# Last cross-attention of a fused block: the first norm tile's transposes behind the query product, and the last two passes' transposes inside the dense product

### What does this kernel compute?

```python
features_n = rmsnorm(features, fn_w)
Q = rmsnorm(einsum(text, Wq) + Wq_b, qn_w)
K = rmsnorm(einsum(features_n, Wk) + Wk_b, kn_w)
attended = softmax(Q @ K.T * scale) @ features_n        # x = x + attended
...
x = layernorm(x)                                        # input of the clustered layer
dots = softmax(x @ centroids.T / 0.1)                   # "similarity"
hits = dots > 0.01
out = where(any(hits, axis=1)[:, None] & any(hits, axis=0)[assignments][None, :],
            x @ weight.T + bias, 0)                     # "dense"
```

### Which lines change?

In pass 3 PE runs the transposes of norm tile 0 behind the query product and behind a key transpose, where they stood before the query product. The similarity of tile 0 moves behind `attend(1)` and `k_product(7)`. ScalarE and VectorE follow: in pass 3 the key squares and `k_read` stand behind the exponentials or the row maximum, the normalisation of tile 0 behind them, and the copies of the transposed norm behind the key's. The two passes behind the loop are written out. In each, `p_transpose` stands in the dense product ahead of its last slice, and the norm's transposes stand behind the scores (first) or two slices into the dense product (second). In the last dense product but one, the norm's transposes stand behind three slices instead of two.

```diff
@@ -1251,7 +1251,7 @@
                     scores(b)
                 if 0 <= a:
                     q_transpose(a)
-                if 0 <= c:
+                if 0 < c:
                     norm_transpose(c)
                 q_proj(p, b)
                 if p == 0:
@@ -1262,7 +1262,9 @@
                     k_transpose(p + 2)
                 if p < 3:
                     norm6_transpose(5 + p)
-                if 0 <= c:
+                if p == 3:
+                    norm_transpose(0)
+                if 0 < c:
                     similarity(c)
                 if 0 < b:
                     attend(b)
@@ -1270,22 +1272,31 @@
                     if p == 0:
                         pe.wait_ge(FS["x_add"], 3 * NT)
                     k_product(p + 4)
+                if p == 3:
+                    similarity(0)
                 if b == 0:
                     attend(0)
                 if 0 <= d:
                     dense(d)
-            for p in range(NT, NT + 2):
-                scores(p - 2)
-                if p == NT:
-                    q_transpose(NT - 1)
-                dense(p - 4)
-                norm_transpose(p - 3)
-                p_transpose(p - 2)
-                attend(p - 2)
-                similarity(p - 3)
-            dense(NT - 2, 0, 2)
+            scores(NT - 2)
+            norm_transpose(NT - 3)
+            q_transpose(NT - 1)
+            dense(NT - 4, 0, 3)
+            p_transpose(NT - 2)
+            dense(NT - 4, 3, KT)
+            attend(NT - 2)
+            similarity(NT - 3)
+            scores(NT - 1)
+            dense(NT - 3, 0, 2)
+            norm_transpose(NT - 2)
+            dense(NT - 3, 2, 3)
+            p_transpose(NT - 1)
+            dense(NT - 3, 3, KT)
+            attend(NT - 1)
+            similarity(NT - 2)
+            dense(NT - 2, 0, 3)
             norm_transpose(NT - 1)
-            dense(NT - 2, 2, KT)
+            dense(NT - 2, 3, KT)
             similarity(NT - 1)
             dense(NT - 1, 0, 2)
             pe.wait_ge(C3["hits"], NT)
@@ -1750,19 +1761,24 @@
                 a, b, c = p - 1, p - 2, p - 3
                 if p == 0:
                     hidden_hi(FF[2], NT - 1)
-                if 0 <= c < NT:
+                if 0 < c < NT:
                     ln_norm_act(7, c)
-                if 1 <= p < 5:
+                if 1 <= p < 5 and p != 3:
                     k_squares(p + 3)
                 if 0 <= a < NT:
                     qT_hi(a)
                 if 0 <= b < NT:
                     exps(b)
-                if 0 <= c < NT:
+                if p == 3:
+                    k_squares(p + 3)
+                    ln_norm_act(7, 0)
+                if 0 < c < NT:
                     ln_hi(next_ln, c)
-                if 0 <= a < NT:
+                if 0 <= b < NT and p in (3, NT):
+                    pT_hi(b)
+                if 0 <= a < NT and p != 3:
                     f_hi(a)
-                if 0 <= b < NT:
+                if 0 <= b < NT and p not in (3, NT):
                     pT_hi(b)
                 if p == 0:
                     act.wait_ge(FS["gate_a"], 3 * NT)
@@ -1770,6 +1786,9 @@
                     kT_hi(3)
                 if 2 <= p < 6:
                     kT_hi(p + 2)
+                if p == 3:
+                    ln_hi(next_ln, 0)
+                    f_hi(a)
                 if p < 3:
                     ln_hi(6, 5 + p)
                 if p < NT:
@@ -2338,12 +2357,14 @@
                     stats_after(FF[2], 6, NT - 1)
                     dve.wait_ge(FS["hid_tr"], 3 * NT)
                     link(V.memset(s_sb[:, 0:P], 0.0))
-                if 1 <= p < 5:
+                if 1 <= p < 5 and p != 3:
                     k_read(p + 3)
                 if 0 <= d - 1 < NT - 1:
                     keep(d - 1)
                 if 0 <= b < NT:
                     row_max(b)
+                if p == 3:
+                    k_read(p + 3)
                 if 0 <= a < NT:
                     mean_square("q", a, 8, 0)
                     qT_lo(a)
@@ -2365,6 +2386,8 @@
                     kT_lo(3)
                 if 2 <= p < 6:
                     kT_lo(p + 2)
+                if p == 3:
+                    ln_lo(next_ln, 0)
                 if p < 3:
                     ln_lo(6, 5 + p)
                 if 0 <= c < NT and p < NT:
```

### What did one profiled run look like?

How to read it: one execution, slowest core, us unless ns; L and a number is a source line. 1 busy time by engine, 2 the same in 40 slices (tenths; PEclk the granted TensorE clock), 3 DMA queues, 4 the chain that set the end, 5 groups by cost and what they waited for, 6 DMA issues and landing times.

```text
span 1547.6 us, 27826 instructions
## 1 busy us (share of the span) xinstructions
PE 1498.1 (97%) x9676; PEld 1320.0 (85%) x9676; DVE 1004.9 (65%) x2474; ACT 819.7 (53%) x2862; POOL 380.8 (25%) x389
## 2 busy tenths in 40 slices
PE   8999999999999999989999999999999999889997
PEld 7999999999989998877888888888888887777785
DVE  7556556655665568866655666665666688798775
ACT  4456455544554455436565656556556563555542
POOL 5102010201021011223232323232232331543420
PEclk9999999999999999999999999999999999999998
DMA  5100100100010101010101010101010110111001
GB/s 212 35 28 28 42 28 28 46 25 28 28 55 5 48 19 52 29 41 28 42 28 42 29 42 28 42 28 42 28 44 27 36 55 8 39 39 59 27 8 58
DMA packets 14767, 60.21 MB, mean 39 GB/s; under 512 B 2100, under 2 KB 3508, under 8 KB 9640
## 3 DMA queue, kind: packets, MB, share of 16 engines
q1 hardware_dynamic: 14632, 58.46, 10.8%
HBM read 56.36 MB, written 2.10 MB: 38 GB/s over the span
## 4 chain that ended last, share of the span: by engine, by line
PE 59%; issue 26%; DVE 8%; POOL 4%; ACT 3%; DMA 0%; SPq 0%; POOLq 0%; DVEq 0%; ACTq 0%
PE psY L904 14%; PE psQ L823 11%; PE psKV L845 8%; PE psSO L792 3%; PE psSO L891 2%; PE psTP L855 2%; PE psSO L793 2%; PE psQ L808 2%; POOL wo L505 1%; PE psTP L875 1%; PE psQ L1189 1%; PE psQ L748 1%; PE psTP L808 1%; PE psKV L1235 1%; PE psSO L1218 1%
## 5 line engine op out<-in xcount | busy, mean ns | idle before, releaser
L904 PE MATMUL psY<-wo,oT 128*128 128x512 f32 x1536 | 384.8, 399 | 0.9 <-POOL wo L505 0.3
L904 PEld LDWEIGHTS psY<-wo,oT 128*128 128x128 f32 x1536 | 278.2, 188 | 64.9 <-POOL wo L505 2.3
L505 POOL TENSOR_TENSOR wo<-stage_o,wo 128x512 fp32r<-128x512 f32 x68 | 87.3, 1314 | 306.9 <-ACT wo L1334 306.9
L1334 ACT ACTIVATE pT<-psTP 128x512 fp32r<-128x512 f32 (+1 forms) x128 | 62.9, 491 | 162.2 <-PE psTP L875 162.2
L614 POOL TENSOR_TENSOR rms<-ms_eps,minus_half 128x5 f32<-128x5 f32 x64 | 74.8, 1168 | 281.3 <-DVE ms_eps L1975 278.8
L1426 ACT ACTIVATE prob<-wide,neg_mx 128x128 f32<-128x128 f32 x256 | 99.8, 391 | 82.1 <-DVE neg_mx L1962 82.1
L1423 ACT ACTIVATE prob<-s_sb,neg_mx 128x64 f32<-128x64 f32 x256 | 86.0, 337 | 94.0 <-DVE neg_mx L1962 94.0
L1807 DVE TENSOR_TENSOR pT<-psTP,pT 128x512 fp32r<-128x512 f32 (+1 forms) x128 | 71.3, 557 | 75.7 <-ACT pT L1334 74.6
L1807 DVE TENSOR_TENSOR v<-psKV,v 128x128 fp32r<-128x128 f32 x64 | 18.7, 292 | 140.4 <-ACT v L1334 140.4
L845 PEld LDWEIGHTS psKV<-wkv,arena 128*128 128x128 f32 x768 | 99.8, 190 | 9.1 <-DVE kT L1999 4.7
L845 PE MATMUL psKV<-wkv,arena 128*128 128x256 f32 x768 | 103.4, 284 | 1.3 <-DVE kT L1999 1.3
(11 more groups left out here) (332 smaller groups left out, 3439.6 us busy)
## 6 DMA issues: line engine op xcount, KB each, us to landing
stage_o<-in_wo SPq DMA_DIRECT2D x16, 1024.0 KB, 4.8
stage_q<-in_wq SPq DMA_DIRECT2D x15, 1024.0 KB, 5.2
stage_kv<-in_wkv SPq DMA_DIRECT2D x12, 512.0 KB, 3.6
stage_q<-in_ctx SPq DMA_DIRECT2D x16, 256.0 KB, 2.9
stage_o<-in_ctxT SPq DMA_DIRECT2D x2, 1024.0 KB, 4.9
stage_q<-in_base SPq DMA_DIRECT2D x2, 1024.0 KB, 5.0
out<-x_res SPq DMA_DIRECT2D x8, 256.0 KB, 2.3
stage_q<-in_wq SPq DMA_DIRECT2D x4, 256.0 KB, 6.4
```

What stands on the lines that cost most here:

```text
L505: g.tensor_tensor(dst[LO], stage, dst[HI].bitcast(f32), ALU.subtract).then_inc(ld[done or what + "_lo"], 1)
L904: m = mm(psY[:], oT[:, ol, h, :], wo[:, wl, h, :], start=h == 0 and i == 0, stop=h == HQ - 1 and i == 2)
L1334: copy = lambda o, i: nc.scalar.activation(o, i, ACT.Copy)
```

### How long did it take before?

| quantity | value |
| --- | --- |
| time, median of 3 | 1549.55 us (1549.09 to 1551.36) |
| profiled execution | 1549.7 us, span 1547.6 us |
| PE busy over the span | 1498.1 us, 97% |
| granted PE clock over the span | 0.991 |
| granted PE clock, 1433.50 to 1457.00 us | 0.93 |
| granted PE clock, 1457 to 1468 and 1468 to 1480 us | 1.00 |
| granted PE clock, 1509 to 1520 and 1520 to 1529 us | 0.84 |
| first 9 matmuls of a query product (chain) | 3.65 us in pass 3, 2.07 us in later passes |
| 12 matmuls of a similarity (chain) | 2.29 and 2.56 us in the passes behind the loop, 1.43 us in pass 3 |

### What was predicted before the run?

The prediction took PE, with three waits and the lowered clock after each, to bound the kernel. It summed 4.3 us gained behind the loop and in the tail, less 3.1 lost in pass 3, to 1.2 us faster: 1548.4 us, range 1544.8 to 1551.6.

### What happened to the run time?

Run time stayed within half a per cent, down by 0.2%.

The changed kernel takes 1547.33 us (median of 20 runs, 1544.77 to 1549.79), the kernel before 1550.88 us on the same chips (20 runs). One run of the kernel before took 5038.06 us and is left out of the ratio. The ratio is 0.998, 95% interval 0.9973 to 0.9987. By the ratio that is 3.1 us faster, between 2.0 and 4.2; the two medians lie 3.55 us apart. The forecast was 1548.4 us and 1.2 us faster.

What follows compares the result with a forecast made beforehand.

Steps and rivals of the forecast that it cites:

- 1.7 us up to the end of the first attention product: First pass behind the loop: most of the 1.79 us wait goes, about 0.3 stays; with the clock, 1.7 us gained.
- 2.3 us to the second: Second pass behind the loop: 1.50 us wait, slow similarity and scores go, less a wait of about 0.7: 2.3 us gained.
- 0.3 us in the tail: After the second attention product behind the loop: the tail brings 0.3 us of gain.
- the slow similarity and scores: Second pass behind the loop: similarity and scores slowed by the lower clock, 0.86 and 0.4 us, go.
- a new wait of 0.7: Second pass behind the loop: a wait of about 0.7 us for the probabilities is taken off the gain.
- that of 0.3 us in the first pass: First pass behind the loop: about 0.3 us of wait stays because exponentials and copies finish just in time.
- PE would then idle 2.1 us in pass 4: Ahead of pass 4's norm transposes: PE idles 2.1 us because tile 1's add stands behind the maximum of similarity 0.
- The early probabilities' transpose: Pass 3: the probabilities' transpose, behind nine query matmuls, comes about 1.4 us too soon.
- 0.3 us lost by the later add: Pass 3: add at 1459.5 us instead of 1458.60, pass 4 norm transposes at about 1463.4 against 1463.17; smallest loss 0.3 us.
- a query product at the lower clock: Behind the 2.1 us idle of pass 4: the query product, 2.07 us before, runs 1.6 us longer at the lower clock.
- the earlier wait: Pass 3: the 1.4 us wait of the early probabilities' transpose may cost another 1.7 us.
- a likely loss of 3.1 us: Pass 3: loses between 0.3 and 3.6 us, likely 3; entered in the net as 3.1 lost.

### Why was the prediction right in direction and range, and where it was off?

The change was forecast 1.2 us faster (1548.4 us, range 1544.8 to 1551.6) and came out 3.1 us faster (2.0 to 4.2), at 1547.33 us. The forecast started from 1549.55 us, the median of 3 runs, where 20 runs gave 1550.88; so the time is 1.1 us off and the gain 1.9. The measured ratio of 0.998 lies on the border between "within 0.2%", which had a chance of 0.60, and "faster by over 0.2%", which had 0.27.

**The main cause** of the gain lies in the two passes behind the loop. With only those changed, the kernel took 1545.14 us, 0.9976 of before (0.9967 to 0.9985); with only pass 3 changed, 1550.46 us, 1.0004 (0.9994 to 1.0013). The kernel before took 1549.21 us beside them. From the scores of tile 6 to the last matmul, 31.33 us became 26.90, 4.43 less. With nothing moved but matmuls of unused result put into the two waits of PE there (1.79 and 1.50 us), so that the granted clock stayed at 1.00 (2.4 GHz) instead of falling to 0.50 (1.2 GHz) behind each, the same stretch took 29.50 us. So, the clock counted first, 1.8 us of the 4.43 is the clock and 2.6 us is the tighter order. Both figures are of one trace each; the time of the kernel with the filled waits, 0.9994 of before (0.9985 to 1.0003), is by itself not clear of zero.

**Behind the loop: right in the sum, less so in its terms.** The forecast summed 1.7 us up to the end of the first attention product, 2.3 us to the second, 0.3 us in the tail, together 4.3. Its terms for the second (1.50 for the wait, 0.86 and 0.4 for the slow similarity and scores, less a new wait of 0.7) add up to 2.1 and not 2.3. Measured between starts: 7.80 to 6.06 us (1.74), 10.69 to 8.71 (1.98), 12.84 to 12.13 (0.71), together 4.43. The forecast wait of about 0.7 us for the second probabilities was 0.99, and that of 0.3 us in the first pass did not come; the slow scores gave back 0.67 us (2.11 to 1.44 us from their start to the next) instead of 0.4, and the tail 0.71 instead of 0.3. These misses offset each other in the sum.

**Pass 3 gives part of the gain back: right in mechanism.** The forecast said that filling PE's 1.88 us wait before the norm transposes of pass 3 brings nothing, because VectorE adds tile 1 only behind the maximum of similarity 0, which the change puts behind the key product, and that PE would then idle 2.1 us in pass 4. It idled 2.20 us, and from the add to those transposes it took 3.70 us, as forecast (3.7). With the add put ahead of that maximum and nothing else touched, the wait was gone, the kernel took 1543.65 us against 1546.08 with the change on the same chip, and the stretch from the scores of tile 1 to the norm transposes of pass 4 took 14.11 instead of 16.47 us. Of these 2.4 us 0.9 went back later, into a new wait of 0.75 us in pass 4. The early probabilities' transpose was forecast to wait 1.4 us; it waited 0.95.

**What failed is the price put on pass 3, above all on its clock.** The forecast had 0.3 us lost by the later add, added 1.6 us for a query product at the lower clock behind the 2.1 us wait and up to 1.7 us for the earlier wait, and came to a likely loss of 3.1 us. In the three traces that have both waits (the change twice, and pass 3 alone) the clock stayed at 1.00 behind either, and the nine query matmuls of pass 4 took 2.08 us along the critical path in both traces of the change. So the 1.6 us, and what was counted for the earlier wait, did not come. The 0.3 us was also mis-added: an add at 1459.5 and 3.7 us from there give 1463.2 us against 1463.17 before, and not 1463.4.

Measured from the scores of tile 1 to those of tile 6, which takes in all of pass 3 and its effects, the change took 60.47 us. The trace of before took 60.54, with its clock down in pass 3: against it, which was the forecast's yardstick, nothing is lost. The old order of pass 3 at full clock took 58.97: against it 1.50 us is lost. With the 4.43 us gained behind the loop, the net would be 4.5 us if the kernel before always lost its clock in pass 3, and 2.9 us if it never did. The 3.1 measured (2.0 to 4.2) lies near the second, but this is an inference, and the times do not resolve the 1.50 us by themselves. That the measured time lies in the stated range is owed in part to the width of the range, which reached down to a pass 3 that costs next to nothing; the likely loss of 3.1 us appears in no trace.

The forecast took one trace's clock as a property of the order. The trace of the kernel before shows its 1.88 us wait followed by nine query matmuls in 3.89 us; the trace of the kernel with only the last passes changed has the same wait of 1.88 us at the same place and 2.33 us for the same nine. Against the trace of before alone, the stretch from the scores of tile 1 to the norm transposes of pass 4 looked unchanged (16.60 to 16.47 us); against the same order at full clock, 15.03 us, it is a loss. The Trainium skill, TensorE: Matmul & The Clock Gate, section What's actually happening, says that the number of matmuls at the lower clock differs from run to run of the same kernel. These traces agree, of two kernels that are the same up to there on every engine: 3.89 and 2.33 us for the same nine behind the same wait.

How often the old order of pass 3 loses its clock was not counted: it did in two of three traces. So how much of the 3.1 us comes from executions of before with a slow pass 3 stays open.

### What carries over to other kernels?

When a wait is filled by moving work ahead of it, follow what moves back: here the similarity slid behind a 2.7 us key product, and VectorE, which reads it in program order ahead of the next tile's add, idled 3.3 us before it could do either. Look in each engine's list for what stands between the late result and the next step of the chain; one call moved on VectorE took the 2.2 us wait out, worth 1.5 us in the trace once the next wait had come (2.4 us by medians). Even so the filled wait of pass 3 had only moved on: two shorter waits of 0.95 and 0.75 us stood for the one of 1.88, and at full clock the two orders took 59.01 and 58.97 us. And price a lowered clock as a chance, from several traces, not as a term that every wait brings.

### What was not expected of the hardware?

PE waits of nearly the same length were followed by a fallen clock in some traces and not in others. The waits of 1.79 and 1.50 us behind the loop were followed by a fall to 0.50 in both traces that have them. The 1.88 us wait of pass 3 was followed by one in two of three traces. The wait of 0.95 us of the new order was followed by none in four, and that of 2.20 us by none in three, although it is the longest of all. Length of the wait alone does not tell, in these traces, whether the clock falls.
